# A graph attention layer on one core: the rows of the select's penalty product

### What does this kernel compute?

```
h = relu(layernorm(x))                                  # 12,500 nodes, 32 features
xl = einsum('ni,nio->no', h, hetero_w[node_type]) + hetero_b[node_type]
eae = lrelu(edge_attr @ edge_attr_w)                    # 400,000 edges, 16 attributes
x_i, x_j = xl[dst], xl[src]                             # gathers of node rows by edge
alpha = lrelu(concat([x_i, x_j, ete, eae]) @ att_w)     # ete: lrelu(edge_type_emb[edge_type])
alpha = exp(alpha - segment_max(alpha, dst)[dst])
alpha = alpha / (segment_sum(alpha, dst)[dst] + 1e-16)
out = x + segment_sum(concat([x_j, eae]) @ lin_w * alpha, dst)
```

### Which lines change?

The one-hot of the slots (slot_a, slot_b) and the penalty table (slot_pen) get 128 partitions in place of 14. VectorE sets the two one-hots to zero once, ahead of the chunks, and goes on writing only their first 14 rows in each chunk. The penalty product in `select` has the same text and now contracts over 128 rows, of which 114 of the weights are zero. The zeroing waits for the last products of the node stage, whose buffers lie in the same place.

```diff
-        slot_a = sb_at("slot_a", [GN, TS_A, ROW], fp32r, -(-slot_place // 32) * 32)
-        slot_b = sb_at("slot_b", [GN, TS - TS_A, ROW], fp32r, -(-(slot_place + 4 * TS_A * ROW) // 32) * 32 + 32)
-        slot_pen = sb("slot_pen", [GN, VW, GN], fp32r)
+        slot_a = sb_at("slot_a", [P, TS_A, ROW], fp32r, -(-slot_place // 32) * 32)
+        slot_b = sb_at("slot_b", [P, TS - TS_A, ROW], fp32r, -(-(slot_place + 4 * TS_A * ROW) // 32) * 32 + 32)
+        slot_pen = sb("slot_pen", [P, VW, GN], fp32r)
...
-            v.tensor_scalar(slot_pen[:], free98[0:GN, 0:GN].unsqueeze(1).broadcast_to([GN, VW, GN]), part[0:GN, :],
+            v.tensor_scalar(slot_pen[:], free98[:, 0:GN].unsqueeze(1).broadcast_to([P, VW, GN]), part[:],
                             OUT_OF, ALU.not_equal, ALU.mult).then_inc(slot_pen_ready, 1)
...
+            dve.wait_ge(hmT_mm, NODE_ITERS)
+            dve.wait_ge(tab_mm, NODE_ITERS)
+
+            step(v.memset(slot_a[:].bitcast(fp32), 0.0))
+            done(v.memset(slot_b[:].bitcast(fp32), 0.0))
+
...
-                v.tensor_scalar(slots_of[:, :, 0:P], slot_sb[u][:, edges], part[0:GN, :], None,
+                v.tensor_scalar(slots_of[0:GN, :, 0:P], slot_sb[u][:, edges], part[0:GN, :], None,
                                 ALU.is_equal).then_inc(ready, 1)
```

### What does the profiler show before the change?

The page is one execution under the profiler, slowest core; times in us unless marked ns, Lnnn a source line. Parts: engine busy times, 40 slices in busy tenths (PEclk is TensorE's granted clock), DMA queues, the critical chain, the costliest instruction groups (busy, mean ns, idle before and its releaser), DMA issues.

```text
span 3445.6 us, 66568 instructions
## 1 busy us (share of the span) xinstructions
PE 3192.0 (93%) x21488; PEld 2574.0 (75%) x21488; DVE 2962.6 (86%) x7239; ACT 901.0 (26%) x2094; POOL 2495.9 (72%) x2629
## 2 busy tenths in 40 slices
PE   7899999999999999999999999999999999999900
PEld 6687787777787778778777778778778777878700
DVE  6798898888898889889889889889888988989835
ACT  3223222222222322222232322223232222222200
POOL 2577777777777777777777777777777777777556
PEclk6799999999999999999999999999999999999955
DMA  3433333233232333323233333323333232335322
GB/s 118 115 72 84 78 74 88 71 84 79 72 90 71 90 72 82 80 72 90 71 86 76 82 80 73 90 71 90 72 82 80 72 90 72 90 72 142 81 72 73
DMA packets 186002, 284.22 MB, mean 82 GB/s; under 512 B 73954, under 2 KB 140986, under 8 KB 185212
## 3 DMA queue, kind: packets, MB, share of 16 engines
q1 hardware_dynamic: 76796, 165.55, 15.8%
q0 software_dynamic: 84768, 52.50, 11.7%
q10 hardware_dynamic: 24288, 64.79, 5.2%
HBM read 210.13 MB, written 72.48 MB: 82 GB/s over the span
## 4 chain that ended last, share of the span: by engine, by line
PE 67%; DVE 20%; issue 7%; POOL 3%; DMA 0%; DVEq 0%; ACTq 0%; ACT 0%; POOLq 0%; SPq 0%
PE ps_misc L834 44%; DVE sel_a L1144 11%; PE ps_pick L848 10%; PE ps_misc L836 6%; PE ps_attr L858 4%; DVE gath L1158 3%; DVE dscore L1166 2%; DVE slot_a L1146 1%; DVE sel_b L1144 1%; PE ps_misc L804 1%; POOL hib L639 1%; PE ps_msg L869 1%; PE ps_pick L878 1%; POOL hi_f L639 1%; POOL dst_f L639 1%
## 5 line engine op out<-in xcount | busy, mean ns | idle before, releaser
L598 POOL DMA_INDIRECT gath<-table_dram,meta x2500 | 2366.9, 947 | 850.6 <-issue 710.3
L834 PE MATMUL ps_misc<-parts,sel_a 128*128 128x462 f32 x5250 | 1201.9, 380 | 30.1 <-DVE gath L1158 29.2
L834 PEld LDWEIGHTS ps_misc<-parts,sel_a 128*128 128x128 f32 x5250 | 964.0, 189 | 137.7 <-DVE gath L1158 37.8
L834 PE MATMUL ps_misc<-parts,sel_b 128*128 128x462 f32 x3500 | 805.6, 381 | 13.7 <-DVE gath L1158 3.6
L834 PEld LDWEIGHTS ps_misc<-parts,sel_b 128*128 128x128 f32 x3500 | 645.0, 189 | 102.5 <-DVE gath L1158 29.4
L848 PE MATMUL ps_pick<-s_dst,onehot 122*128 122x128 bf16 x9375 | 630.4, 219 | 15.7 <-DVE s_dst L1298 13.4
L848 PEld LDWEIGHTS ps_pick<-s_dst,onehot 122*128 122x128 bf16 x9375 | 539.2, 98 | 136.6 <-issue 121.6
L1158 DVE TENSOR_REDUCE gath<-ps_misc 128x33 f32<-128x462 f32 x625 | 395.9, 633 | 247.2 <-PE ps_misc L836 237.6
L1166 DVE TENSOR_REDUCE dscore<-ps_pick 128x4 f32<-128x512 f32 x875 | 521.3, 618 | 1.5 <-PE ps_pick L848 1.3
L728 ACT ACTIVATE wts<-args 128x50 f32<-128x50 f32 x125 | 30.8, 246 | 1694.0 <-DVE args L1257 1687.6
L1144 DVE TENSOR_SCALAR sel_a<-dst_f,part_group 128x384 fp32r<-128x384 f16 x875 | 465.4, 603 | 0.0
(11 more groups left out here) (237 smaller groups left out, 1933.9 us busy)
## 6 DMA issues: line engine op xcount, KB each, us to landing
hib<-digit_dram SPq DMA_DIRECT2D x125, 612.5 KB
rows_dram<-rows ACTq DMA_DIRECT2D x125, 437.5 KB, 4.9
gath<-table_dram,meta POOLq DMA_INDIRECT x2500
attr<-edge_attr_t_in SPq DMA_DIRECT2D x125, 200.0 KB
dst_f<-sel_code_dram SPq DMA_DIRECT2D x125, 160.0 KB
hib<-digit_dram SPq DMA_DIRECT2D x250, 50.0 KB
rows_dram<-no_rows ACTq DMA_DIRECT2D x1, 8575.0 KB, 42.3
hib<-digit_dram SPq DMA_DIRECT2D x250, 25.0 KB
```

What stands on the lines that cost most here:

```text
L598: nc.gpsimd.indirect_dma_start(gath[u][:, t, :], None, table_dram, bass.IndirectOffsetOnAxis(ap=meta_sb[u][:, t:t + 1], axis=0)).then_inc( ...
L834: nc.tensor.matmul(ps_sel, rows_of[:, g, at, 0:P], parts[:, k, g, :], start=(g == 0 and k == 0), stop=False)
```

### How long did it take before?

| what | value |
|---|---|
| time, median of 3 runs | 3455.5 us (3450.79 to 3455.84) |
| the profiled execution, its own time | 3447.39 us |
| its span | 3445.6 us |
| PE busy | 3192.0 us (93%) |
| DVE busy | 2962.6 us (86%) |
| POOL busy | 2495.9 us (72%) |
| L598 POOL gathers, x2500 | 2366.9 us busy, 850.6 us idle before them, 710.3 us of it "issue" |
| L834 PE select products of 128 rows, x8750 | 1201.9 + 805.6 us, mean 380 and 381 ns |
| L836 PE penalty products of 14 rows, sel_a side, x375 | 177.3 us, mean 473 ns |
| L1158 DVE maximum over the slots, x625 | 395.9 us busy, 247.2 us idle before them |

### What was expected?

TensorE and GpSimd were taken to share the limit in the chunks, GpSimd's gathers hiding most of TensorE's saving. 20 us from the gathers plus 16 us at the end, off 3455.5 us, gave 3419 us, range 3400 to 3440.

### What happened to the run time?

Change in run time: -1.1%.

The changed kernel takes 3414.7 us (median of 5 runs, 3413.4 to 3417.5) against 3453.0 us before (5 runs, 3450.8 to 3455.8): a ratio of 0.989, 95% interval 0.9876 to 0.9904. The profiled span went from 3445.6 to 3411.6 us, 34.0 us less.

The account below looks back on a forecast made before the run.

Parts of the forecast that it names:

- The sum: Whole kernel: 20 us from the gathers plus 16 us at the end, 36 us of 3455.5, so 3419 us.
- 20 us from the gathers: GpSimd in the chunks: about 20 of the gathers' 3143.5 us were waits for VectorE, and those go.
- 16 us from the end: Last chunk: the last message additions come 2 to 4 us after the last gather instead of 19.4, about 16 us less.
- That GpSimd would hide the rest: Chunks: TensorE's saving of some 320 us doesn't reach the end, because 20 gathers take 24.9 us of a chunk.
- The gap ahead of the penalty load: TensorE in the chunks: the 14-row product's load starts 0.31 us late through the height change; 128 rows remove this.
- The gap behind it: TensorE, load after the penalty product: 0.22 us late, also put to the height change; 128 rows remove this.
- That VectorE would wait for the gathers in every chunk: Chunks: with TensorE faster, the front runs ahead and VectorE waits for gathers, so last additions follow by 2 to 4 us.
- The rival, a lower clock of TensorE: Chunks: idle TensorE lowers its clock, products take up to twice as long, some 3480 us; slower had chance 0.05.
- The zeroing: Ahead of the chunks: the two memsets cost about 1 us, beside gathers already running.

### Why was the prediction right?

**What set the outcome.** Before the change TensorE took 25.2 us a chunk on average and GpSimd's 20 gathers needed 24.9 us. The weight load of the 14-row penalty product, the only one of fewer than 80 rows in the chunks, started 0.32 us late behind the loads of 128 rows, 199 us over 625 products; with 128 rows 13 us are left. TensorE fell below the pace of the gathers, and from there the gathers set the end but for some 2 us. That is why some 209 us less on TensorE gave 34 us less span. It is shown twice: with the penalty product left out of the changed kernel the time stayed, 3411.6 against 3414.7 us, and so did the gathers', 3126.2 against 3125.9 us; and with two of the 20 gathers of a chunk left out, the same change was worth 94 us (3451.1 to 3357.1 us). That it is the height and nothing else of the change shows in two more: with the zeroed layout but only 14 rows read, 3456.5 us (3462.0 us for the kernel before beside it), and, with the two gathers left out, 3462.6 us with 64 rows but 3348.8 us with 65.

**The sum.** Forecast: 20 us from the gathers and 16 us from the end, 3419 us. The profiled span fell by 34.0 us: the gathers began 1.0 us earlier, took 17.6 us less (3143.5 to 3125.9; forecast were 3124), and the last message additions came 3.8 in place of 19.4 us after the last gather, 15.6 us less; what follows took 174.7 in place of 174.4 us. 1.0 + 17.6 + 15.6 - 0.3 = 33.9. The timed medians, 3453.0 and 3414.7 us, differ by 38 us.

**That GpSimd would hide the rest** was right. The rows that said so were its own: a gather every 1.25 us, 20 to a chunk, though the page called it 72% busy and left the 0.30 us between two gathers to "issue".

**The gap ahead of the penalty load, ascribed to the height**, was right, and it is a step: 0.32 us with 14, 32 and 64 rows, 0.02 us with 65 and 128. The Trainium skill, TensorEngine Tiling (Array Packing), section Key Properties, says "Changing tiling mode (not just tile) drains the TensorE", and its section Available Configurations lists modes of 32, 64 and 128 rows. The runs here agree with a bound between 64 and 128 rows and put it between 64 and 65; they don't tell 32 rows from 64. That a 14-row product is such a change of mode is an inference from this agreement, which no run shows by itself. The way in cost 0.32 us behind float32 products of 128 rows; with the 14-row product ahead of the select it was 0.18 us behind float32 products of 80 rows and 0.10 us behind bf16 ones. The way out cost 0.22 us ahead of a float32 product.

**The gap behind it was ascribed wrongly** in four cases of five. The 0.22 us ahead of a bf16 load stand behind a 128-row float32 product too, so the change freed 1.67 us a chunk and not 2.6, and 209 us in all and not some 320. What the gap hangs on is argued from what these places share, float32 ahead and bf16 behind; no run changed the type alone. The sum didn't hang on it, as either is more than the gathers let through, but the room was smaller than the prediction had it: 25.2 - 2.6 us would have put TensorE 2.3 us a chunk below the gathers, and where two gathers of a chunk were left out it came to 24.48 us, about 0.5 us below.

**That VectorE would wait for the gathers in every chunk** was too strong: it did 71 times in 125 chunks, 86.4 us. Where the loop turns it stands still for 2.4 to 2.7 us that the profile puts to "issue", and the gathers get ahead again. In the last four chunks it didn't wait for them either: it came to the last additions by itself, 3.8 us after the last gather. With the penalty product left out it did wait there, 1.24 us, and the additions started 1.5 us after the last gather. So the forecast 2 to 4 us after it came true, but not by the wait that was to bring it; that is in part luck.

**The rival, a lower clock of TensorE**, exists and is small. In the changed kernel it waited 1.61 us at 1639 us for VectorE's maximum, its next 14 loads took 4.37 in place of 2.81 us, and the granted clock of that stretch (1640 to 1645 us) was 0.66, part of it at 1.2 GHz. The select products of the first three tiles grew from 1201.9 to 1219.0 us over the run, which fits such stretches. The gathers covered that.

**The zeroing** cost nothing that shows: with it and the new layout, but a product of 14 rows, 3456.5 us against 3462.0 us for the kernel before. The forecast of about 1 us ahead of the chunks was too small to check.

**A step that the prediction left out** is how little would have done. With 128 rows in one tile of the five the kernel took 3431.8 us and the gathers already ended at 3235.5 us, 16 us earlier than before; the end brought nothing yet, with the last additions 18.7 us behind, because TensorE's 25.08 us a chunk were still above the gathers' 25.03. With two tiles it took 3433.8 us: VectorE held TensorE up for as long as it had gained. The further 17 us or so are there with all five; three and four weren't tried.

### What carries over to other kernels?

- Keep a product on the side of the 64-row step on which its neighbours are: one of 64 rows or fewer among those of more cost TensorE 0.10 to 0.32 us going in, the most behind float32 products of 128 rows, and 0.22 us coming out to a float32 product. Rows of zero weights up to 65 or 128 cost nothing that showed. Look for a lone "issue" gap before a load of few rows.
- Before you price a saving, find the engine with the next-longest pace, by the spacing of its instructions and not by its busy share. Here 1.67 us of a chunk were freed on TensorE, and the pace fell by 0.26 us (25.21 to 24.95), where the gathers stopped it.
- Look at the end of the loop by itself: who is ahead when the other has done its last piece. Nearly half of this gain (15.6 of 34.0 us) was the order of two engines there.

### What did the runs show of the hardware?

- The step lies between 64 and 65 rows: 121 us of idle before 375 loads against 8 us, and 3462.6 against 3348.8 us for the whole kernel where 18 of the 20 gathers of a chunk are left.
- From float32 products of 128 rows to bf16 ones of 128 and 122 rows the load waits 0.22 us; behind the float32 products of the attributes, of 80 rows and 80 columns, it is 0.13 us (1512.97 to 1513.10 in the changed kernel). From bf16 to float32 of 128 rows nothing shows.
- A wait of TensorE of 1.61 us at 1639 us in the changed kernel was followed by 14 loads in 4.37 us in place of 2.81, at a granted clock of 0.66 (1640 to 1645 us); a wait of 1.63 us at 1514 us in the same run was followed by 14 loads in 2.82 us, at a granted clock of 1.00 (1510 to 1517 us). The length of the one wait didn't decide it.
- GpSimd issues an indirect gather every 1.25 us at best, in every run: 0.94 us of work and 0.30 us that no run here shortened.
- VectorE stands still for 2.4 to 2.7 us at 23 of the 24 turns of the loop of five chunks, 58 us in all, before and after the change. It matters more than its size: before the change a chunk within the loop took TensorE 24.78 us (1502.06 to 1526.84), a little less than the gathers' 24.9; the chunk with the turn took about 26.5 us (1526.84 to 1553.28) and brought the mean above them. Whether a longer loop body would avoid that wasn't tried.
